# Attention chain of a fused block: token sums from a ones column, centring on VectorE, head variances from a query Gram

### What does this kernel compute?

```python
xn = layernorm(x)
# attention without a softmax, 32 heads of 8 features
q, k, v = split(xn @ Wqkv.T + b)
ctx = (q @ k.T) @ v                         # for each head
ctx = groupnorm(ctx)                        # mean and variance of a head over tokens and its 8 features
attn = ctx @ out_w.T + out_b
# feed-forward with 9 paths, one chosen for each token
m = k0 * xn[t-1] + k1 * xn[t] + k2 * xn[t+1]
path = argmax(tanh(m @ Wo1 + bo1) @ Wo2 + bo2)
ffn = layernorm(xn + (m @ W1[path] + b1[path]) @ W2[path] + b2[path])
out = x + attn + ffn
```

### Which lines change?

The Gram tiles carry a column of ones, so that their last columns are the token sums; before, ScalarE summed while it copied the transposed tokens, and VectorE added the parts up. The product of token sums is taken off the Gram matrix by two VectorE operations on PSUM, where two split TensorE products did it; the mean terms of key and value are likewise added on VectorE in `head_blocks`. One product of 512 columns carries query and value weights through the Gram matrix, and the query part gives a 128 by 128 `query_gram` for each chunk. The quadratic form is taken with that and `kv`, without `map_` and its copy. On VectorE `mix(1)` moves ahead of the token sum, and `query_columns` ahead of `head_blocks`; on TensorE the last Gram tile moves ahead of the first hidden product, the spread of the token sums behind the first halves of two hidden products, and `hidden(5)` ahead of `maps`. Core of the diff:

```diff
-            def gram_upper():
-                act.wait_ge(gram_done, 1)
-                nc.scalar.activation(gram[:, 0, :], ps_gram[:, 0:D], ACT.Copy).then_inc(gram_upper_ready, 1)
-                nc.scalar.activation(gram[:, 1, P:D], ps_gram[:, D + P:2 * D], ACT.Copy)
+            def token_rows():
+
+                act.wait_ge(spread_done, 1)
+                nc.scalar.activation(sum_rows[:, :], ps_chain[:, 0:D], ACT.Copy).then_inc(sum_rows_ready, 1)
+
+            def gram_queries_values():
+
+                for m in range(DC):
+                    act.wait_ge(gram_qv_done, m + 1)
+                    nc.scalar.activation(gram_qv[:, m, :, 0:P],
+                                         ps_gram_qv[m][:, :].rearrange("p (a n) -> p a n", n=P),
+                                         ACT.Copy).then_inc(gram_qv_ready, 1)
+
+            def query_products():
+
+                act.wait_ge(query_done, 1)
+                nc.scalar.activation(query_gram[:, :, :],
+                                     ps_query[:, 0:DC * (P + 1)].rearrange("p (c n) -> p c n", n=P + 1),
+                                     ACT.Copy).then_inc(query_ready, 1)
 
...
-            def constants():
-
-                link(nc.vector.tensor_scalar(bk_parts[:, :], bk_row, part_rows[0:SPLIT_ROWS, :], float(S),
-                                             ALU.mult, ALU.mult))
-                nc.vector.scalar_tensor_tensor(bk_parts[64:65, :], bk_row[64:65, :], float(S),
-                                               bk_parts[64:65, :].bitcast(F32), ALU.mult, ALU.subtract)
+            def key_bias():
+
+                for c in range(DC):
+                    last = nc.vector.scalar_tensor_tensor(bk_picked[:, c, :], bk_rows[:, chunk(c)], 1.0, ident, ALU.mult,
+                                                          ALU.mult, accum_out=bk_col[:, c:c + 1])
+                last.then_inc(bk_ready, 1)
+
...
             def token_sum():
-                dve.wait_ge(xnT_ready, DC * PAIRS)
-                nc.vector.tensor_reduce(tok_sum[:, :], col_sum[:, :, :], AX_X, ALU.add).then_inc(tok_sum_ready, 1)
-
-            def sum_parts():
-
-                dve.wait_ge(sum_row_done, 1)
-                s_row = ps_chain[:, 0:D]
-                nc.vector.tensor_scalar(sum_rows[:, 0, :], s_row[0:SPLIT_ROWS, :], part_rows[0:SPLIT_ROWS, :], None,
-                                        ALU.mult)
-                link(nc.vector.tensor_scalar(sum_rows[:, 1, :], s_row[0:SPLIT_ROWS, :], -1.0 / S, None, ALU.mult))
-                nc.vector.tensor_tensor(sum_rows[64:65, 0, :], s_row[64:65, :], sum_rows[64:65, 0, :].bitcast(F32),
-                                        ALU.subtract)
-                nc.vector.scalar_tensor_tensor(sum_rows[32:33, 1, :], s_row[32:33, :], -1.0 / S,
-                                               sum_rows[32:33, 1, :].bitcast(F32), ALU.mult,
-                                               ALU.subtract).then_inc(sum_parts_ready, 1)
-
-            def mean_value():
-
-                dve.wait_ge(v_row_done, 1)
-                link(nc.vector.scalar_tensor_tensor(v_row[:, :], ps_value[0:SPLIT_ROWS, 0:D], 1.0 / S, bv_row,
+
+                dve.wait_ge(gram_done, 1)
+                sums = ps_gram[:, D:D + P + 2:P + 1]
+                nc.vector.tensor_scalar(minus_mean[:, :], sums, -1.0 / S, None, ALU.mult)
+                nc.vector.tensor_copy(tok_sum[:, :], sums).then_inc(tok_sum_ready, 1)
+                for c in range(DC):
+                    nc.vector.tensor_copy(gram_qv[:, c, :, P], ps_gram[:, D + (P + 1) * c:D + (P + 1) * c + 1]
+                                          .to_broadcast([P, 2 * DC]))
+
+            def centre_gram():
+
+                dve.wait_ge(sum_rows_ready, 1)
+                dve.nop(nofuse=True)
+                nc.vector.scalar_tensor_tensor(gram[:, 0, :], sum_rows[:, :], minus_mean[:, 0:1], ps_gram[:, 0:D],
+                                               ALU.mult, ALU.add).then_inc(gram_upper_ready, 1)
+                nc.vector.scalar_tensor_tensor(gram[:, 1, P:D], sum_rows[:, P:D], minus_mean[:, 1:2],
+                                               ps_gram[:, D + 1:D + 1 + P], ALU.mult, ALU.add).then_inc(gram_upper_ready, 1)
+
+            def value_mean():
+
+                dve.wait_ge(value_done, 1)
+                nc.vector.scalar_tensor_tensor(mean_value[:, :], ps_value[:, 0:D], 1.0 / S, bv_rows, ALU.mult,
+                                               ALU.add).then_inc(value_ready, 1)
+
+            def head_blocks():
+
+                dve.wait_ge(kv_done, 1)
+                dve.wait_ge(bk_ready, 1)
+                link(nc.vector.scalar_tensor_tensor(key_sum[:, :], bk_col[:, :], float(S), ps_kv[:, P:2 * (P + 1):P + 1],
                                                     ALU.mult, ALU.add))
-                link(nc.vector.tensor_copy(v_parts[:, :], v_row[:, :]))
-                nc.vector.tensor_tensor(v_parts[32:33, :], v_row[32:33, :], v_parts[32:33, :].bitcast(F32),
-                                        ALU.subtract).then_inc(v_parts_ready, 1)
-
-            def head_blocks():
-
-                dve.wait_ge(kv_done, 1)
-                nc.vector.tensor_tensor(kv[:, :, :], halves(ps_chain, DC * P),
+                dve.wait_ge(value_ready, 1)
+                dve.nop(nofuse=True)
+                for c in range(DC):
+                    last = nc.vector.scalar_tensor_tensor(kv_full[:, c, :], mean_value[:, chunk(c)], key_sum[:, c:c + 1],
+                                                          ps_kv[:, (P + 1) * c:(P + 1) * c + P], ALU.mult, ALU.add)
+                link(last)
+                nc.vector.tensor_tensor(kv[:, :, :], kv_full[:, :, :],
                                         head_mask.rearrange("p (o n) -> p o n", o=1).to_broadcast([P, DC, P]),
                                         ALU.mult).then_inc(kv_ready, 1)
 
...
             def query_columns():
 
-                dve.wait_ge(q_sum_done, 1)
+                dve.wait_ge(query_ready, 1)
                 nc.vector.tensor_copy(q_cols[:, :, 1], bq_col)
-                nc.vector.scalar_tensor_tensor(q_cols[:, :, 0], ps_small[:, 0:DC], 1.0 / S, bq_col, ALU.mult,
+                nc.vector.scalar_tensor_tensor(q_cols[:, :, 0], query_gram[:, :, P], 1.0 / S, bq_col, ALU.mult,
                                                ALU.add).then_inc(q_cols_ready, 1)
 
             def feature_means():
...
-                    last = nc.vector.scalar_tensor_tensor(quad[:, c, :], ps_chain[:, D * c:D * (c + 1)], 1.0,
-                                                          mapT[:, c, :], ALU.mult, ALU.mult,
+                    last = nc.vector.scalar_tensor_tensor(quad[:, c, :], ps_quad[:, chunk(c)], 1.0,
+                                                          kv[:, c, :], ALU.mult, ALU.mult,
                                                           accum_out=square_sum[:, c:c + 1])
...
             token_sum()
             dve.wait_ge(late_in, 16)
             bias_blocks()
-            constants()
-            sum_parts()
-            mix(1)
+            key_bias()
+            centre_gram()
+            value_mean()
             choose(0)
-            mean_value()
             path_rows(0)
             mask(0)
             mask(1)
             path_biases()
             mask(2)
+            row_biases()
             choose(1)
+            query_columns()
             head_blocks()
             mask(3)
-            query_columns()
             w2_last_low()
             path_rows(1)
             mask(4)
...
             def gram_tile(t):
 
-                for c in range(DC):
-                    mm(ps_gram[:, D * c + P * c:D * (c + 1)], xn[:, t, chunk(c)], xn[:, t, P * c:D],
-                       start=(t == 0 and c == 0), stop=False, skip_group_check=True)
+                if t == 0:
+                    pe.wait_ge(ones_made, 1)
+                at = 0
+                for c in range(DC):
+                    n = D + 1 - P * c
+                    last = mm(ps_gram[:, at:at + n], xn[:, t, chunk(c)], xn[:, t, P * c:D + 1],
+                              start=(t == 0 and c == 0), stop=(t == TILES - 1 and c == DC - 1), skip_group_check=True)
+                    at += n
+                if t == TILES - 1:
+                    last.then_inc(gram_done, 1)
 
...
-            def sum_row():
+            def token_spread():
 
                 pe.wait_ge(tok_sum_ready, 1)
                 for c in range(DC):
-                    last = nc.tensor.transpose(ps_chain[0:SPLIT_ROWS, chunk(c)],
-                                               tok_sum[:, c:c + 1].to_broadcast([P, SPLIT_ROWS]), ident)
-                last.then_inc(sum_row_done, 1)
+                    last = nc.tensor.transpose(ps_chain[:, chunk(c)], tok_sum[:, c:c + 1].to_broadcast([P, P]), ident)
+                last.then_inc(spread_done, 1)
 
             def value_row():
 
                 pe.wait_ge(attn_w_in, 16)
                 for c in range(DC):
```

(150 more changed lines are left out.)

6 lines of the change are left out of this document (2 added, 4 removed).

### What does the profiler show before the change?

The page is one execution under the profiler, slowest core; times in us unless marked ns, Lnnn a source line. Parts: engine busy times, 40 slices in busy tenths (PEclk is TensorE's granted clock), DMA queues, the critical chain, the costliest instruction groups (busy, mean ns, idle before and its releaser), DMA issues. The chain is left out here.

```text
span 84.6 us, 1157 instructions; the slowest of 8 cores (81.8 to 84.6 us)
## 1 busy us (share of the span) xinstructions
PE 69.2 (82%) x402; PEld 55.9 (66%) x402; DVE 65.1 (77%) x148; ACT 28.4 (34%) x59; POOL 42.2 (50%) x41
## 2 busy tenths in 40 slices
PE   4990869998988039999999995999999999999200
PEld 1320658987756037238899882898889999999200
DVE  2317597799999998119799798799943997999980
ACT  6000319478410804700946991202250000032000
POOL 0033378479800650410498658446398926336720
PEclk9999655799999955589999999999999999999965
DMA  1698999950000000000000000000000000000363
GB/s 27 171 267 206 295 332 336 351 217 24 0 0 0 0 0 8 0 0 0 4 0 0 0 0 0 8 0 0 0 0 0 0 0 8 0 0 0 124 236 136
DMA packets 2917, 5.82 MB, mean 69 GB/s; under 512 B 224, under 2 KB 2400, under 8 KB 2784
## 3 DMA queue, kind: packets, MB, share of 16 engines
q1 hardware_dynamic: 2912, 5.75, 21.7%
HBM read 4.70 MB, written 1.05 MB: 68 GB/s over the span
## 5 line engine op out<-in xcount | busy, mean ns | idle before, releaser
L307 POOL TENSOR_TENSOR hm_lo<-hm,hm_hi 128x512 fp32r<-128x512 f32 (+1 forms) x10 | 13.5, 1362 | 14.0 <-ACT hm_hi L419 14.0
L882 PE MATMUL ps_bank<-xm_hi,w_hi 128*128 128x512 f32 x20 | 9.2, 460 | 0.0
L834 PE MATMUL ps_bank<-w_hi,hm_hi 128*128 128x256 f32 x32 | 9.2, 287 | 0.0
L419 ACT ACTIVATE hm_hi<-hm 128x512 fp32r<-128x512 f32 (+1 forms) x10 | 6.1, 627 | 9.2 <-DVE hm L604 9.2
L834 PE MATMUL ps_bank<-w_lo,hm_hi 128*128 128x256 f32 x32 | 9.0, 281 | 0.0
L834 PE MATMUL ps_bank<-w_hi,hm_lo 128*128 128x256 f32 x32 | 9.0, 280 | 0.0
L740 DVE SCALAR_TENSOR_TENSOR x_sb<-z,z_rstd,x_sb 128x256 f32<-128x256 f32 x8 | 7.0, 915 | 1.8 <-issue 1.5
L884 PE MATMUL ps_bank<-xm_hi,w_lo 128*128 128x512 f32 x20 | 8.4, 420 | 0.0
L291 POOL TENSOR_TENSOR xm_lo<-xm,xm_hi 128x512 fp32r<-128x512 f32 x4 | 5.4, 1380 | 5.2 <-ACT xm_hi L401 5.2
L870 PE MATMUL ps_bank<-xn 128*128 128x256 f32 (+1 forms) x32 | 8.0, 401 | 0.0
L870 PEld LDWEIGHTS ps_bank<-xn 128*128 128x128 f32 x32 | 6.9, 244 | 0.9
(11 more groups left out here) (144 smaller groups left out, 173.9 us busy)
## 6 DMA issues: line engine op xcount, KB each, us to landing
w_sb<-w SPq DMA_DIRECT2D x2, 640.0 KB, 11.3
attn_w_sb<-attn_w SPq DMA_DIRECT2D x1, 1280.0 KB, 14.5
x_sb<-x SPq DMA_DIRECT2D x4, 256.0 KB, 6.1
late_sb<-late SPq DMA_DIRECT2D x1, 935.0 KB, 11.0
out<-x_sb SPq DMA_DIRECT2D x3, 256.0 KB, 2.2
out<-x_sb SPq DMA_DIRECT2D x2, 128.0 KB, 1.8
early_sb<-early SPq DMA_DIRECT2D x1, 73.0 KB, 2.4
```

The lines of the kernel that those rows point to most:

```text
L307: nc.gpsimd.tensor_tensor(hm_lo[g][0:r, j, :], hm[0:r, m % SLOTS, :], hm_hi[g][0:r, j, :].bitcast(F32), ALU.subtract).then_inc(hm_lo_ready, 1)
L419: nc.scalar.activation(hm_hi[g][0:r, j, :], hm[0:r, m % SLOTS, :], ACT.Copy).then_inc(hm_hi_ready, 1)
L834: last = mm(ps, a, r, start=(i == 0 and not started), stop=(i == len(todo) - 1 and ended))
L882: mm(ps_h[n][:, :], w1_hi[:, c, chunk(j)], xm_hi[:, g, c, :], start=(c == 0), stop=False)
```

### How fast was the old version?

| | before |
|---|---|
| time, median of 3 | 86.95 us (86.39 to 87.28) |
| span of the profiled execution, slowest core | 84.6 us (cores 81.8 to 84.6) |
| mean granted TensorE clock, by core | 0.897 (the slowest core) to 0.976 (a core of 81.8 us) |
| busy share: TensorE, VectorE, ScalarE, GpSimd | 82%, 77%, 34%, 50% |
| granted TensorE clock from 25 to 30, 30 to 35, 35 to 40 us | 0.96, 0.50, 0.86 |
| TensorE busy from 25 to 30, 30 to 35, 35 to 40 us | 2.02, 3.97, 5.00 us |
| VectorE busy from 40 to 45, 45 to 50, 50 to 55 us | 4.45, 4.51, 4.23 us |

### Faster or slower?

Run time went up by 8.1%.

The changed kernel takes 94.92 us (median of 5 runs, 93.0 to 95.25), the kernel before 86.95 us. The ratio is 1.081, with a 95% interval of 1.069 to 1.094: about 8% slower. In some runs some cores of one die get a lower clock (0.82 beside 0.95 in a run of the kernel before) and the time is some per cent longer, so all ratios and intervals leave these runs out (of the changed kernel those of 93.0 and 93.65 us are left), and where too few are left none is given.

What follows compares the result with a forecast made beforehand. Bounds: TensorE's 3.7 us wait for the first routing with half clock behind it, then VectorE's pace. Terms -1.2 + 1.2 + 1.1 + 0.4 - 0.3 give about 1.2 us later, partly absorbed; forecast 87.6 us, range 85.3 to 89.5.

Steps and rivals of the forecast that it cites:

- The first routing comes about 1.2 us earlier: Ahead of the first choice on VectorE: 2.9 and 1.7 us go, 2.5 us replace them, and the centring waits for ScalarE.
- The variance's input comes about 1.2 us later, by the moved query columns and the longer head blocks: VectorE's path to the variance: -1.2 + 1.2 + 1.1 + 0.4 - 0.3 us, some of it perhaps taken up by earlier VectorE work.
- the 1.5 us that the terms gave: Head blocks on VectorE: +1.1 us for four operations in place of one, +0.4 us for the copy they wait for.
- From there TensorE has about 10.6 us of gapless work and a fixed tail: Behind the variance's input: about 10.6 us of TensorE work without gaps before the attention row, then a fixed tail.
- the savings on TensorE: Some 1.5 us of the 1.97 us quadratic form and 1 us of the maps, lying where TensorE can wait for VectorE.
- The way to the other side: the clock does not fall: Shorter stand before the first routing keeps the clock, slow stretch gives back some 2.5 us: 85.3 us; faster by over 1%: 0.33.
- the product with query and value weights: On TensorE before the second scores: from about 2.2 to 3.4 us as its columns double, taking back the 1.2 us.

### Why was the prediction wrong?

It said slower, by under 1% (87.6 us, at most 89.5; 0.45 for slower by over 1%), and the kernel became 8% slower: medians of 94.92 against 86.95 us, ratio 1.081. The direction was right and the size was not, nor the mechanism.

The main cause is the order in which the steps were put into the engines' lists, not the new arithmetic: it makes VectorE late twice in mid-kernel, by work put in front and by GpSimd operations that hold this work up, TensorE stands 3.7 us and then 2.9 and 1.4 us, and behind these waits it works at half clock. With the token sum put back ahead of the second mixing on VectorE, and the rounding of w2 moved ahead on ScalarE and GpSimd, all arithmetic of the change kept, the kernel took 87.37 us, 1.3% over before (0.1 to 2.6%). With the order left as it is and only idle matmuls put into the waits, so that the clock holds, it took 88.56 us, 3.1% over before (2.5 to 3.7%). The two results overlap and don't add. Not tried is the move of w2 in the kernel before, so that a part of the first result may be a gain of its own and not a loss taken back.

- **The first routing comes about 1.2 us earlier.** This step failed. The median core had it 1.4 us later (31.19 against 29.79 us). The sum counted the operations taken off VectorE ahead of the choice and overlooked that `mix(1)`, 5.8 us with its wait, had moved ahead of the token sum, on which TensorE's next step hangs: TensorE stood 3.7 us there. Some 1.9 of these 5.8 us came only at the new place, beside GpSimd operations (3.29 us for its first half in place of 1.42). The same single move in the old kernel costs 2.8% (2.2 to 3.3%); undone in the changed kernel it brings the first routing to 27.28 us.
- **The variance's input comes about 1.2 us later, by the moved query columns and the longer head blocks.** This sum failed too: it came 4.6 us later on the median core, and from the last scores to it the core took 16.0 us in place of 12.3. (The forecast of 87.6 us also lies below its own sum, 86.95 + 1.2 = 88.15, without a row for the difference.) The four operations of the head blocks and their wait for the copy were seen, and kv came 1.8 us later behind the last scores, close to the 1.5 us that the terms gave. What was missed is that the copy of the query products also holds up the rounding of w2 on ScalarE behind it, and so moves a 2.35 us GpSimd operation onto VectorE's path: a 0.42 us operation took 2.03 us and a 0.48 us one 1.49 us. With the rounding moved away both were back at 0.42 and 0.48 us and the stretch from kv at 8.05 us in place of 10.02; the time was 91.94 us, 6.5% over before (6.1 to 7.0%).
- **From there TensorE has about 10.6 us of gapless work and a fixed tail.** The tail was fixed (20.9 us from the output map, before 21.0), the 10.6 us were not: from the head spread to the output map the median core took 9.74 us in place of 7.85 us, at half clock. The prediction took the savings on TensorE (the quadratic form fell from 1.97 to 0.69 us, the maps by half) as worth nothing. That work, and `hidden(5)`, had filled the time in which VectorE makes the means; without it TensorE stood 2.9 us and then 1.4 us, where it had stood 1.0 us. With w2 rounded earlier the standing only moved, to 0.3 and 3.5 us. With idle matmuls in these waits the stretch was 7.85 us again. That the savings themselves did harm is likely but not shown, as no run put that work back.
- **The way to the other side: the clock does not fall.** It fell more, not less: behind the start there was one stretch of half clock in each core before, and two in seven of the eight cores in the changed kernel. The prediction gave the clock a price only on the side of gain, though the profile before has a clock of 0.50 from 30 to 35 us, right behind a 3.7 us wait.
- **Right:** the product with query and value weights, estimated at 3.4 us, took 3.70 us, and the head blocks with their wait did lengthen the way to kv.

It adds to this that the reported time is that of the slowest core. The same wait ahead of the token spread costs the cores differently; stretches of the changed kernel, core 1 and then core 5:

```profile
20.00:28.00 8.00, 4.26 (x24) 3.15 (x22) 5.41 (x13) 3.30 (x6) 3.47 (x3) 1.00 0.02 7
28.00:36.00 8.00, 7.34 (x42) 3.90 (x42) 5.18 (x15) 2.71 (x6) 2.93 (x3) 1.00 0.01 2
```

```profile
20.00:28.00 8.00, 4.60 (x13) 3.39 (x13) 4.66 (x15) 2.21 (x4) 2.94 (x3) 0.61 0.01 2
28.00:36.00 8.00, 8.00 (x32) 5.67 (x33) 3.28 (x10) 2.17 (x5) 0.99 (x2) 0.54 0.01 2
```

Both stood 3.7 us. Core 1 (89.0 us) kept full clock through the two stretches, core 5 (91.6 us) had 0.61 and 0.54, and core 5 is the one that is timed. With idle matmuls in all waits the cores lay between 84.5 and 86.5 us, in the changed kernel between 87.9 and 91.6 us.

What stays open is the remainder of 1.3% with both moves: whether it is the half clock behind the 3.56 us wait for the variance, which the lengths of the stretches allow, or the VectorE operation of 2.2 us in place of 0.95 on the way to the variance, beside GpSimd, was not tried.

### What carries over to other kernels?

When a step moves in one engine's list, look up who waits for each step that it now stands in front of, what GpSimd does beside its new place, and on the other engines what the new waits hold up; here one line's place cost 2.8% in the old kernel. Work taken from TensorE where it then waits for another engine gains nothing there. Price a new wait at its own length plus the half-clock stretch behind it, on the unluckiest core. Idle matmuls in the waits are a cheap test of how much of a loss is clock (here 5 of 8 points).

### What did the runs show of the hardware?

- A wait of 3.7 to 4.0 us before the token spread was followed by half clock on seven cores and not on the eighth; one of 2.9 us before the head average, with one of 1.4 to 2.9 us behind it, on all eight. In the kernel with both moves, waits of 2.6 to 2.8 us before the first routing were followed by it on six of the eight. The Trainium skill ("TensorE: Matmul & The Clock Gate", section "What's actually happening") says that the throttled state is the default and activity releases it; the run with idle matmuls agrees, with a clock of 1.00 from 20 to 64 us on all cores, the idle products being of zeros alone.
- Half-clock work hides later waits: the changed kernel reached the first routing without waiting on its slowest core, because it was still busy at half clock when the choice was ready at 30.4 us; the core that kept full clock waited 0.66 us there.
- A VectorE operation on 128x2 elements (`dev`) took 2.20 to 2.23 us on all eight cores of the changed kernel (slowest core: 54.64 to 56.85 us), and ended with the second of two GpSimd subtractions back to back (53.99 to 55.61 and 55.58 to 56.84 us). In the kernel before it took 0.95 or 0.96 us (50.50 to 51.45) and ended with the first of the two (49.62 to 51.41 and 51.37 to 52.63 us). So its length goes by when a GpSimd operation ends, not by its own size; why it got through between the two in the one kernel and not in the other stays open.
- The first half of `mix(1)` took 1.41 or 1.42 us on all eight cores of the kernel before, with GpSimd idle, and 3.25 to 3.52 us beside GpSimd's subtractions, in the changed kernel and in the kernel before with `mix(1)` moved alone.
